# The front of a fused attention and mixture-of-experts block: mask rows, variances and rows of maxima sent another way

### Which function is being tuned?

```python
# x, ctx: (32, 128, 256) f32; bias: (1, 16, 128, 128); mask: (32, 128), true = key left out
# 16 heads of 16; 2 shared and 8 routed experts of 512, the best 2 per token
q = shape(layernorm(x) @ q_w.T + q_b); k = shape(ctx @ k_w.T + k_b); v = shape(ctx @ v_w.T + v_b)
attn = where(mask, -inf, einsum("bhqd,bhkd->bhqk", q, k) * 16 ** -0.5 + bias)
probs = where(mask, 0, softmax(attn)); probs = probs / max(probs.sum(-1), 1e-6)
x = x + tanh(g_xattn) * (einsum("bhqk,bhkd->bhqd", probs, v) @ o_w.T + o_b)
n = layernorm(x)
logits = n @ router_w.T + expert_bias; rw, sel = top_k(logits, 2); rw = softmax(rw)
ffn(n, w1, w2, w3) = silu(n @ w1.T) * (n @ w3.T) @ w2.T
x = x + tanh(g_ffn) * (sum of both shared ffn(n) + sum over sel of rw * ffn_sel(n))
```

### What was edited?

The mask is loaded as 16 rows of a pair each, scaled, and copied from SBUF into each key stack (before: through a DRAM scratch, m_scr). `ln_variances` uses one `bn_aggr` per sequence and one scaling, in place of seven small operations per group. ScalarE issues the DMA of the row of maxima for pairs 0 to 3 (`EARLY` is 4), SyncE for the others. The x loads of groups 3 to 5 move from ScalarE's queue to SyncE's, group 3 before the loop; weight chunks 0 and 1 are staged in the buffers of the score bias instead of the attention weights, chunk 0 before the loop. The context load stands ahead of the key stack for the first four pairs. The output projection of the first pairs goes to bank psH instead of psP and drops a wait for the query parts. Some setup steps change places.

```diff
 SHARED_AFTER = (12, 15, 18, 21, 24, 27)
-PIECES_IN = ((), (0,), (1,), (2, 3), (4, 5)) + ((),) * 12
+PIECES_IN = ((0,), (1,), (2,), (3,), (4, 5)) + ((),) * 12
 X_CUTS = (0, 2, 4, 8, 16, 24, B)
...
         stats = sb("stats", [P, B, 6], F32)
-        ln_tmp = sb("ln_tmp", [P, 2, B], F32)
         pad_row = sb("pad_row", [P, 2, RW], F32)
-        mean = sb("mean", [P, B], F32)
+        moments = sb("moments", [P, B, 2], F32)
+        mean = moments[:, :, 0]
+        mrow_raw = sb("mrow_raw", [P, 2 * S], U8)
         rstd = sb("rstd", [P, B], F32)
...
         qkbias = carve([4], F32, 4)
-        mrow_raw = carve([S], U8, 1)
-        mrow16 = carve([S], F16, 2)
+        mrow16 = carve([2 * S], F16, 2)
         const_row = hlo[0].rearrange("p (a b) -> p a b", a=2)
...
-        m_scr = nc.dram_tensor("m_scr", (B, S), F16).ap()
         xrows = nc.dram_tensor("xrows", (NPAIR, 2, P, D), F32).ap().rearrange("n w p d -> n p w d")
...
         idents = sem("idents")
-        stage_in = [sem(f"stage_in{n}") for n in range(3)]
+        stage_in = [sem(f"stage_in{n}") for n in range(5)]
         stage_hi = sem("stage_hi")
...
         table_set = sem("table_set")
-        mask_out = sem("mask_out")
         zero_out = sem("zero_out")
...
         def stage_slot(k):
-            return k % 2 if k < SHARED_CHUNKS else (k - SHARED_CHUNKS) % 3
+            return 3 + k if k < 2 else k % 2 if k < SHARED_CHUNKS else (k - SHARED_CHUNKS) % 3
...
         def staged(slot):
-            return stage[:, slot, :] if slot < 2 else ysb_flat
+            return stage[:, slot, :] if slot < 2 else ysb_flat if slot == 2 else bq_raw[:, slot - 3, :]
...
         def stage_turn(k):
             if k < SHARED_CHUNKS:
-                return k // 2 + 1
+                return max(k // 2, 1)
             n = (k - SHARED_CHUNKS) // 3 + 1
             slot = stage_slot(k)
-            return n + ((SHARED_CHUNKS + 1 - slot) // 2 if slot < 2 else 0)
+            return n + (2 if slot < 2 else 0)
...
         def stage_parts(k):
...
         def bank_out(n):
             return psH if n + 1 < EARLY else psT
+
+        def bank_o(n):
+            return psH if n + 1 < EARLY else psP
...
         def bank_s(n):
...
             def load_chunk(w):
...
                 if w < 2:
+                    sp.wait_ge(bq_set, 2)
+                elif w < 4:
                     sp.wait_ge(weights_hi, 4)
...
                 else:
-                    sp.wait_ge(cleared_rest, 2 * b)
+                    sp.wait_ge(cleared_rest, 8 * b)
                 for t, at, k, ready in ((KS, ROW_MAX, 1, ks_in), (QS, ROW_MASK, 0, qs_in)):
...
                     sp.dma_start(KS[b][HD * j:HD * j + HD], kp_of[n == 1][:, part]).then_inc(ks_in[b], 16)
-                keep = m_scr[2 * n:2 * n + 2, :].rearrange("b t -> (b t)").partition_broadcast(NH)
-                sp.dma_start(KS[b][ROW_MASK:ROW_MASK + 1], keep.unsqueeze(0)).then_inc(ks_in[b], 16)
+                sp.dma_start(KS[b][ROW_MASK:ROW_MASK + 1], mrow16[n:n + 1, :].unsqueeze(1).to_broadcast([1, NH, 2 * S]))\
+                    .then_inc(ks_in[b], 16)
...
             def stack_queries(n):
...
-            def max_row(n, b):
+            def send_max_row(n, b):
                 sp.wait_ge(mrow_ready, 2 * n + b + 1)
                 sp.dma_start(QS[n % 3][ROW_MAX:ROW_MAX + 1, :, b * S:b * S + S], mrow[0:NH, b, :]).then_inc(m_in[b], 16)
+
+            def load_x(q):
+                at, end = X_CUTS[q:q + 2]
+                sp.dma_start(xs[:, at:end, :], x[at:end].rearrange("b s d -> s b d")).then_inc(x_in[q], 16)
...
             def save_rows(n):
...
             load_weights(0)
-            for dst, src in ((qkbias, qkb), (mrow_raw[0:B, :], mask)):
+            for dst, src in ((qkbias, qkb), (mrow_raw[0:NPAIR, :], mask.rearrange("(n b) t -> n (b t)", b=2))):
                 sp.dma_start(dst, src).then_inc(const_in, 16)
...
             sp.wait_ge(setup_dve, 1)
-            sp.dma_start(m_scr, mrow16[0:B, :]).then_inc(mask_out, 16)
-            sp.wait_ge(mask_out, 16)
             stack_keys(0)
...
             load_ctx(2)
-            max_row(0, 0)
             stack_queries(1)
             const_rows_of(2)
+            load_x(3)
+            load_chunk(0)
+
...
             for i in range(NPAIR):
-                max_row(i, 1)
+                if i < EARLY and i + AHEAD + 1 < NPAIR:
+                    load_ctx(i + AHEAD + 1)
+                if i >= EARLY:
+                    send_max_row(i, 1)
                 if i + AHEAD < NPAIR:
                     stack_keys(i + AHEAD)
-                if i + AHEAD + 1 < NPAIR:
+                if EARLY <= i < NPAIR - AHEAD - 1:
                     load_ctx(i + AHEAD + 1)
...
                     stack_queries(i + AHEAD)
-                if i + 1 < NPAIR:
-                    max_row(i + 1, 0)
+                if EARLY <= i + 1 < NPAIR:
+                    send_max_row(i + 1, 0)
+                if i < 2:
+                    load_x(4 + i)
                 for w in PIECES_IN[i + 1]:
...
+            def clear_stack(b):
+                for t in (KS[b], QS[b]):
+                    for part in range(4):
+                        G.memset(flat(t).bitcast(F32)[:, bass.ts(part, HID)], 0.0).then_inc(cleared_rest, 1)
+
             G.memset(ident16[:, :], 0.0).then_inc(idents, 1)
...
             context_low(1)
-            for t in (KS[1], QS[1]):
-                G.memset(flat(t).bitcast(F32), 0.0).then_inc(cleared_rest, 1)
+            clear_stack(1)
             for t in vh[1:]:
...
                 G.memset(t.rearrange("p b h e -> p (b h e)"), 0.0).then_inc(const_rows, 1)
-            for t in (KS[2], QS[2]):
-                G.memset(flat(t).bitcast(F32), 0.0).then_inc(cleared_rest, 1)
+            clear_stack(2)
             context_low(2)
...
                 A.activation(mrow[0:NH, b, :], psT[0:NH, 0:S], ACT.Copy, scale=-1.0).then_inc(mrow_ready, 1)
+                if n < EARLY:
+                    act.wait_ge(mrow_ready, 2 * n + b + 1)
+                    act.dma_start(QS[n % 3][ROW_MAX:ROW_MAX + 1, :, b * S:b * S + S], mrow[0:NH, b, :]).then_inc(m_in[b], 16)
...
             def set_bias(i, n):
...
             normalise(1)
+            keys_high(1)
+            xn_high(1)
+            bias_q_high(1)
             values_high(0)
-            keys_high(1)
-            bias_q_high(1)
-            xn_high(1)
             take_roots(3, 4, 4)
...
                 exponential(i, 0)
-                if i < 2:
-                    load_x(3 + 2 * i)
-                if i == 1:
-                    take_roots(4, 8, 8)
                 if i == 3:
...
                 exponential(i, 2)
-                if j + 1 < NPAIR:
+                if j + 1 < NPAIR and i != 1:
                     normalise(j + 1)
...
                     queries_high(j)
+                if i == 1:
+                    take_roots(4, 8, 8)
                 exponential(i, 4)
...
                 exponential(i, 5)
-                if i == 0:
-                    load_x(4)
                 if i + 1 < NPAIR:
...
                 exponential(i, 6)
+                if i == 1:
+                    normalise(j + 1)
                 if r >= 0:
...
                     pe.wait_ge(vl_ready, n)
-                if n > AHEAD:
+                if n >= AHEAD + EARLY:
                     pe.wait_ge(x1_ready, 2 * (n - AHEAD))
...
                 elif n + 1 < EARLY:
-                    pe.wait_ge(onl_ready, n)
+                    pe.wait_ge(x1_ready, 2 * n)
                 elif n + 1 < NPAIR:
...
                     pe.wait_ge(weights_lo, 4)
-                if n + 1 + AHEAD < NPAIR:
+                if n + 1 < EARLY:
+                    pass
+                elif n + 1 + AHEAD < NPAIR:
                     pe.wait_ge(ql_ready, 2 * (n + 2 + AHEAD))
...
                         for a, w in ((onh, awh), (onl, awh), (onh, awl)):
-                            last = mm(psP[:, bass.ts(b, D)], a[:, b * C + c, :], w[:, 3, c, :],
+                            last = mm(bank_o(n)[:, bass.ts(b, D)], a[:, b * C + c, :], w[:, 3, c, :],
                                       start=(c == 0 and a is onh and w is awh),
...
                 else:
-                    pe.wait_ge(onl_ready, EARLY - 1)
+                    pe.wait_ge(x1_ready, 2 * EARLY - 2)
                 if u in (0, 4):
...
             pe.wait_ge(const_rows, 3)
-            project_v(0)
             pe.wait_ge(xl_ready, 1)
             transpose_xn(1)
+            project_v(0)
             project_q(1)
...
             def ln_variances(at, count, factor):
                 a = slice(at, at + count)
-                mu, d, m2 = mean[:, a], ln_tmp[:, 0, a], ln_tmp[:, 1, a]
-                ln_link(V.tensor_tensor(mu, stats[:, a, 1], stats[:, a, 4], ALU.add),
-                        V.tensor_tensor(d, stats[:, a, 1], stats[:, a, 4], ALU.subtract),
-                        V.tensor_tensor(m2, stats[:, a, 2], stats[:, a, 5], ALU.add))
```

(34 more changed lines are left out.)

### What does the profiler show before the change?

One profiled execution on the slowest core, in us unless ns is written; L12 is line 12 of the kernel. 1 busy time (PEld: TensorE's weight loads), 2 busy tenths in 40 slices (PEclk: granted clock), 3 DMA queues, 4 the chain that ended last, 5 costly groups with the idle time before them and its releaser, 6 DMA issues.

```text
span 892.1 us, 24101 instructions
## 1 busy us (share of the span) xinstructions
PE 816.0 (91%) x8883; PEld 710.4 (80%) x8884; DVE 561.0 (63%) x1245; ACT 467.5 (52%) x888; POOL 414.1 (46%) x429
## 2 busy tenths in 40 slices
PE   4678778999999999988999999999999999999993
PEld 3567667888888888886888888899999999999862
DVE  6677877878877787775886566554444444444431
ACT  5568868788888888773233333323233233233241
POOL 6345445656656565662057773023443343343332
PEclk9989999999999999999999999999999999999997
DMA  7663353443433343123058766724433433433332
GB/s 208 153 164 91 98 148 97 110 109 109 106 82 102 100 109 89 34 74 109 12 167 251 249 214 201 231 59 69 64 60 66 70 54 65 71 54 64 55 54 24
DMA packets 72197, 94.78 MB, mean 106 GB/s; under 512 B 8720, under 2 KB 62576, under 8 KB 72112
## 3 DMA queue, kind: packets, MB, share of 16 engines
q1 hardware_dynamic: 51536, 59.62, 25.1%
q0 software_dynamic: 16096, 28.75, 15.2%
q10 hardware_dynamic: 4480, 5.24, 1.9%
HBM read 43.68 MB, written 37.13 MB: 91 GB/s over the span
## 4 chain that ended last, share of the span: by engine, by line
PE 69%; DVE 11%; issue 6%; ACT 6%; DMA 5%; POOL 2%; SPq 1%; ACTq 0%; DVEq 0%; POOLq 0%
PE bank L1522 9%; PE bank L1523 9%; PE bank L1524 9%; PE bank L1571 5%; PE bank L1573 5%; PE bank L1574 5%; PE bank L1131 3%; DVE arena L1712 2%; PE bank L1491 2%; PE bank L1183 2%; DMA arena<-xrows 2%; PE bank L1208 2%; PE bank L1321 2%; PE bank L1322 2%; PE bank L1323 2%
## 5 line engine op out<-in xcount | busy, mean ns | idle before, releaser
L1522 PE MATMUL bank<-arena 128*128 128x256 f16 x800 | 218.1, 273 | 0.0
L1523 PE MATMUL bank<-arena 128*128 128x256 f16 x800 | 218.1, 273 | 0.0
L1524 PE MATMUL bank<-arena 128*128 128x256 f16 x800 | 218.1, 273 | 0.0
L787 POOL DMA_INDIRECT out<-arena x71 | 111.0, 1564 | 228.5 <-ACT arena L1074 170.1
L665 POOL TENSOR_TENSOR arena<-arena 128x512 f16<-128x512 f32 x128 | 133.0, 1041 | 107.4 <-ACT arena L889 106.9
L2015 DVE TENSOR_TENSOR arena<-arena,bank 128x512 f32<-128x512 f32 x107 | 73.6, 688 | 156.2 <-PE bank L1524 137.4
L1092 ACT ACTIVATE arena<-bank 128x512 f32<-128x512 f32 x107 | 63.8, 597 | 189.2 <-PE bank L1524 183.3
L1712 DVE TENSOR_REDUCE arena<-bank 128x4 f32<-128x512 f32 x128 | 87.8, 688 | 65.1 <-PE bank L1183 64.4
L1571 PE MATMUL bank<-arena 128*128 (+1 forms) x400 | 109.1, 273 | 1.7 <-DVE arena L2022 1.7
L1573 PE MATMUL bank<-arena 128*128 (+1 forms) x400 | 109.0, 273 | 0.0
L1574 PE MATMUL bank<-arena 128*128 (+1 forms) x400 | 109.0, 273 | 0.0
(11 more groups left out here) (218 smaller groups left out, 2007.4 us busy)
## 6 DMA issues: line engine op xcount, KB each, us to landing
arena<-arena SPq DMA_DIRECT2D x96, 128.0 KB, 3.6
stage<-wall SPq DMA_DIRECT2D x22, 512.0 KB, 4.6
xslots<-pad_row POOLq DMA_DIRECT2D x10, 1040.0 KB, 5.4
arena<-xslots SPq DMA_DIRECT2D x32, 260.0 KB, 3.2
arena<-xrows SPq DMA_DIRECT2D x25, 256.0 KB, 4.4
arena<-ctxT SPq DMA_DIRECT2D x16, 256.0 KB, 3.1
xrows<-arena SPq DMA_DIRECT2D x16, 256.0 KB, 3.1
arena<-wall SPq DMA_DIRECT2D x8, 512.0 KB, 4.8
```

The lines of the kernel that those rows point to most:

```text
L787: G.indirect_dma_start(out, bass.IndirectOffsetOnAxis(ap=tile_id[:, t, w:w + 1], axis=0), ysb[p][:, w, :], None, compute_op=ALU.add).then_ ...
L1522: mm(o, hi, xh[1 + p][:, c, :], start=(c == 0), stop=False)
L1523: mm(o, hi, xl[1 + p][:, c, :], start=False, stop=False)
L1524: last = mm(o, lo, xh[1 + p][:, c, :], start=False, stop=(c == C - 1))
```

### How fast was the old version?

| | |
|---|---|
| median of 3 runs | 893.25 us (892.45 to 895.28) |
| profiled execution | 893.87 us, span 892.1 us |
| granted TensorE clock, mean | 0.98 |
| TensorE matmul busy | 816.0 us, 91% |
| VectorE busy | 561.0 us, 63% |
| ScalarE busy | 467.5 us, 52% |
| GpSimd busy | 414.1 us, 46% |
| chain that ended last | PE 69%, DVE 11%, issue 6%, ACT 6%, DMA 5% |

### Faster or slower?

The edit saved 0.89% of the run time.

| | before | changed |
|---|---|---|
| median | 894.93 us (889.58 to 902.78, 20 runs) | 886.48 us (882.17 to 894.99, 20 runs) |
| ratio | | 0.9911, 95% interval 0.9886 to 0.9937 |
| profiled execution | 893.87 us | 894.99 us, span 893.1 us |

The kernel is faster by 0.9%, about 8 us. The times of the changed kernel stand in two groups: 15 of 20 lie between 882.17 and 887.98 us (median 886.19), five between 891.27 and 894.99 (median 892.39). The execution that was profiled is the longest of the five, so its trace does not show the gain at its end; what it does show is what may set the five apart.

A forecast was written before the change was run, and what follows sets the result against it. TensorE was taken to bound the kernel from about 130 us on, with the change acting ahead of that, where it waits. Savings of 1.8 + 3.5 + 3 + 1 - 2 = 7.3 us gave 886 us, between 880 and 892.

The forecast's parts named there:

- the gain from the row of maxima: First pairs: the row no longer queues behind SyncE's waits; an estimated 3 us together with the freed output projection.
- From the front to the end: Before about 130 us, where TensorE waits: what is saved there should reach the kernel's end nearly in full.
- The mask's hop: Before the first scores: dropping the mask's DRAM trip; about 1.8 us of 4.4 arrive, as the query stack is needed too.
- The transfers: Pair 2's query stack, landing 7.40 us after its last issue beside context and x loads: some 3.5 us come back.
- The output projection and the row: First pairs: projection leaves the bank and wait shared with query projections, row of maxima leaves SyncE's queue: 3 us saved.
- The cost on ScalarE: ScalarE issues eight rows itself and waits for each write, about 0.6 us each, half on the path: 2 us lost.
- The variances: The variance computation loses three dependent steps, worth under 1 us.

### Why was the prediction right in its sum, and where its terms were wrong?

The forecast was 886 us, 7.3 us less than before; measured were 886.48, 0.9% less. The main cause of the gain is that in the first four pairs TensorE waits less; it is no single part but a sum. The only part whose interval stands clear of the whole change's is the output projection of the first pairs, which no longer waits for a later pair's query parts: put back alone, it left the kernel at 0.9975 (0.9946 to 1.0004) of the time before, against 0.9911 (0.9886 to 0.9937) for the whole change. Its bank and its waits were put back together. The other parts are read from medians with overlapping intervals and from traces.

That the sum came out within 1 us is in part luck: the eight rows issued by ScalarE cost 1 to 2 us more than forecast, the variances seem to have given about 2 us more, and one step, the gain from the row of maxima, failed.

**From the front to the end.** The forecast took it that what the front saves reaches the end nearly in full. It does: from the first save of the attention's rows to the end all nine profiles took 770.6 to 774.3 us, though that first save came anywhere from 107.8 to 123.0 us (121.2 in the kernel before).

To set the terms beside what they measured, the upper groups of executions are left out, since they seem to come from a chance of its own (below). The split was made after the fact, from 5 to 15 executions each, so, by the spread within a group, the third column is uncertain by a microsecond or two, and by the intervals of all runs only the projection's line stands clear. It is the median of the lower group over the median of the kernel before on the same chip, less the same of the changed kernel (886.19 / 894.93), times 894.93.

| what was put back alone | forecast | lower groups | all runs |
|---|---|---|---|
| mask through DRAM | 1.8 us | 1.8 us (886.75 / 893.70) | 3.3 us |
| x loads on ScalarE's queue | 3.5 us, with the context loads | 3.2 us (890.20 / 895.76) | 3.5 us |
| context loads behind the key stacks | in the line above | 0.4 us (887.43 / 895.76) | -1.0 us |
| output projection's bank and waits | 3 us, with the row of maxima freed from SyncE | 3.6 us (888.57 / 893.70) | 5.7 us |
| variances in seven operations | under 1 us | 2.8 us (889.83 / 895.76) | 2.4 us |
| rows of maxima by SyncE | -2 us | -3.8 us (881.13 / 893.70) | -3.3 us |

The lines of the third column add up to 8.0 us; the whole change gives 8.7 by the same measure (886.19 / 894.93).

**The mask's hop.** The forecast was that of the 4.4 us by which the key stack could go earlier only 1.8 arrive, since the query stack is needed too. The key stack went from 16.52 to 12.44 us. The query stack went from 19.14 to between 16.16 and 17.92 us in four profiles without the trip and without a long hold of VectorE, and stood at 19.17 with the trip put back. The first scores began at 21.82 to 23.95 us against 25.45 with the trip. Putting the trip back cost 1.8 us in the lower groups. Right, as far as these numbers reach.

**The transfers.** The forecast was 3.5 us from pair 2's query stack, which was said to land 7.40 us after its last issue beside an x load and a context load. The 7.40 us were misread: they are those of the row of maxima of pair 1, issued at 50.13 us behind the stack's copies. The copies landed late too, after 7.2 to 7.9 us, but it was the row that TensorE waited for, 2.40 us. That transfers land late beside the x load holds: with the x loads back on ScalarE's queue the same row took 8.06 us and the copies up to 8.5, TensorE waited 4.10 us for the row in one piece, and the kernel took 891.64 us; in the changed kernel the row took 4.0 us and the copies 3.4 to 4.1, and no such wait is longer than 0.9 us. There the x load is issued 0.4 us behind the row, where it stood 0.8 us ahead of it. The x loads count with the context loads already moved. The context loads add nothing with the x loads moved: put back alone they gave 887.51 us, and ScalarE's wait for one was 1.2 us in place of 4.9.

**The output projection and the row.** One term of 3 us held both, and they go opposite ways. The projection gave 3.6 us or more. That the row of maxima would gain by not queuing behind SyncE's waits is the step that failed: with all rows on SyncE, the rest of the change kept, the kernel took 881.13 us, the fastest of all, and TensorE waited 0.8 us for rows. In the kernel before rows were late, and TensorE waited 3.4 us for two of them. One stood 2.16 us in SyncE's list (written by 47.97, issued at 50.13) and then took 7.40 us to land. With the x loads moved, SyncE's row of the same pair landed in 3.5 us. So it was the other transfers that made the row late, and not the engine that issues it; giving the issue to ScalarE cost 3.3 to 3.8 us.

**The cost on ScalarE** was mis-sized. The forecast took 0.6 us per row and half of them on the path, 2 us. By the two traces, from the start of a row's negation to ScalarE's next operation it takes 0.92 us on average with the issue and 0.19 without, so a row costs 0.73 us and eight rows 5.9 us. The time moved by 3.3 to 3.8 us, some six tenths of that. The price was taken too low, and the share on the path perhaps too. ScalarE issues 0.28 to 0.30 us after the start of its small write, and the issue takes 0.51 to 0.61 us.

**The variances** seem to be mis-sized as well, under 1 us against 2.4 to 2.8 by the medians; their interval overlaps the whole change's, so the size is not shown. The forecast counted three dependent steps. What was saved is seven small operations, of which some take 0.6 to 1.0 us in place of 0.16 while GpSimd is busy: a group of eight took 3.33 us in the old form and 0.84 in the new one, with GpSimd busy at both.

**What the forecast did not see** is the collision that seems to make the two groups. VectorE's scaling of the variances meets GpSimd's row of memsets at 14 us. Of the changed kernel and the seven variants, three profiles show it held for 7.67 or 7.68 us, and those are executions of the upper groups (spans 893.1, 893.8 and 893.6 us); in the five others it (or the first scaling of the old form) took 0.17 to 0.95 us, with spans from 879.0 to 886.5. What sets the profiles apart lies in the front: the three held ones began their first scores at 28.85 to 29.19 us and their first save at 118.8 to 123.0, the five others at 21.82 to 25.45 and 107.8 to 113.9. These are profiles of eight kernels, one of each, and not of one kernel held and free. With GpSimd held back until VectorE is through, none of six executions was long, which six may also be by chance. That kernel was no faster for it: 887.71 us. That a hold explains each long execution is inferred from these profiles, not shown for the unprofiled ones; the gap between the groups of the changed kernel, 6.2 us, fits a hold of 7.67. Such a hold was not seen in the kernel before: there the like operation took 1.51 us, and what its executions of 900 us and more have in them stays open.

The Trainium skill, in SBUF — State Buffer, section Who interferes with whom, says that a `tensor_scalar` of VectorE in a two-port mode contends with GpSimd for a shared pair of ports, and that the later one is blocked until the first one's instruction has finished. The trace agrees that VectorE is the one blocked. It differs in how long: single memsets here take 0.47 us (3.79 for eight) to 0.51 (1.54 for three), and VectorE was kept out across the end of some sixteen of them, until the whole row was done. In three other kernels' profiles VectorE began amid the same memsets and got in after 0.19 to 0.95 us, one or two memsets at most. So here the measured hold decides, and how long it is differs from one execution to the next.

### What carries over to other kernels?

A DMA that an engine issues right after writing its data holds that engine for the write's completion and the issue: here 0.73 us more per row, and some six tenths of it reached the kernel's time. Leave the issue to an idle queue. Before a late transfer is blamed on the queue that issues it, look at what else was moving: here the row of maxima was late beside a 1 MB load, and with the load issued behind it the row landed in 4.0 us. Compare all such rows of two traces, since a single one can be an exception (one of the eight showed 0.39 us where the others showed 0.15 to 0.18). Look in a wait list for in-order waits on data that the operation doesn't use, like the projection's wait for another pair's parts; undoing it, together with a change of bank, gave 3.6 us or more. And when times stand in two groups, profile one of each before attributing a difference to an edit.

### What did the runs show of the hardware?

- One and the same operation of VectorE on two numbers per partition, begun amid the same run of GpSimd memsets, took 0.19, 0.52, 0.95, 7.67, 7.67 and 7.68 us in six executions, one each of six kernels. Where it began in the row of memsets does not decide it: the three long ones began 2.82 or 2.83 us after the row's start, and so did the one of 0.52 us. Cutting each clearing of a stack tensor into four memsets of 0.47 us did not keep VectorE from being held over all of them.
- The granted TensorE clock, averaged over an execution, went with its time: 0.992 for the shortest span (880.3 us) and 0.978 for the longest (893.1 us) of the changed kernel. Between 20 and 30 us of the held execution it was 0.66, so part of that stretch was at the lower of its two levels, 1.2 GHz, after a stretch in which TensorE had been busy 5.00 of 10 us. Which of the two is cause these runs do not separate.
